# Taking the maximum of weight tile 2 later on VectorE, just before its scale is worked out

### Which function is being tuned?

```
# x (2, 1024, 2048), ctx (2, 2048, 2048), W (2048, 2048), centroids (64, 2048)
q1 = fake_quant(layernorm(x), 8/255, 128);  q2 = fake_quant(ctx, 8/255, 128)
x = x + q1 @ q2
h = layernorm(x)
hits = softmax(h @ centroids.T / 0.1) > 0.01          # per row, per cluster
query_sel = any(hits, axis=1)                         # rows that hit any cluster
row_sel = any(hits, axis=0)[assignments]              # output columns whose cluster is hit
dense = h @ W.T + bias
x = x + where(query_sel[:, None] & row_sel[None, :], dense, 0)
```

### What does the change do?

One call of `max_w` for tile 2 is moved on VectorE: from ahead of the softmax of the second batch to behind the selection, directly ahead of `scale_w(2, 0)`.

```diff
                 scale1(i)
             low(1, NT - 1, 3)
-            max_w(2, 0)
 
             shift_logits(1)
             over_threshold(1)
@@
                     scale_w(o + 2, s)
                     low_w(o + 2, s)
 
+            max_w(2, 0)
             scale_w(2, 0)
             finish(0, 0, range(1))
             low_w(2, 0)
```

### What did one profiled run look like?

How to read it: one execution, slowest core, us unless ns; L and a number is a source line. 1 busy time by engine, 2 the same in 40 slices (tenths; PEclk the granted TensorE clock), 3 DMA queues, 4 the chain that set the end, 5 groups by cost and what they waited for, 6 DMA issues and landing times.

```text
span 991.0 us, 13690 instructions
## 1 busy us (share of the span) xinstructions
PE 937.0 (95%) x4938; PEld 440.9 (44%) x4938; DVE 613.9 (62%) x998; ACT 312.5 (32%) x314; POOL 172.9 (17%) x99
## 2 busy tenths in 40 slices
PE   0589999999999999999999999999999999999998
PEld 0234444444464455444444444444444444444443
DVE  7888666986789999987355353553435444354323
ACT  2456676995935453321101011010110101101000
POOL 0014323781336495000000000000000000000000
PEclk9999999999999999999999999999999999999999
DMA  7887875674612002122112011110211101110000
GB/s 287 311 294 259 306 264 191 220 246 148 231 69 76 10 1 86 43 96 85 38 58 63 32 63 44 52 63 32 63 34 61 63 32 63 37 58 21 32 21 32
DMA packets 32499, 103.80 MB, mean 105 GB/s; under 512 B 5584, under 2 KB 5584, under 8 KB 30288
## 3 DMA queue, kind: packets, MB, share of 16 engines
q1 hardware_dynamic: 32336, 103.32, 29.8%
q0 software_dynamic: 128, 0.02, 0.1%
HBM read 86.53 MB, written 16.79 MB: 104 GB/s over the span
## 4 chain that ended last, share of the span: by engine, by line
PE 81%; DVE 12%; issue 2%; ACT 2%; DMA 1%; DVEq 1%; ACTq 0%; SPq 0%
PE ps L1343 20%; PE ps L1345 20%; PE ps L1344 20%; PE ps L1197 19%; DVE XY L783 2%; DVE XY L836 2%; DVE bnst L715 1%; DMA RC<-in_ctx_t 1%; DVE RX L794 1%; DVE RX L825 1%; DVE R L986 1%; ACT XY L503 1%; DMA XY<-in_x 1%; ACT XY L471 1%; PE ps L1180 0%
## 5 line engine op out<-in xcount | busy, mean ns | idle before, releaser
L1343 PE MATMUL ps<-XY,R 128*128 128x512 f16 x1024 | 388.2, 379 | 2.5 <-DVE XY L836 2.0
L1344 PE MATMUL ps<-XY,R 128*128 128x512 f16 x1024 | 388.1, 379 | 0.0
L1345 PE MATMUL ps<-XY,R 128*128 128x512 f16 x1024 | 388.1, 379 | 0.0
L658 ACT ACTIVATE acc<-ps,rsel,osc 128x512 f32<-128x512 f32 x63 | 48.6, 777 | 471.0 <-PE ps L1345 435.3
L1132 DVE TENSOR_TENSOR acc<-acc,RQ 128x512 f32<-128x512 f32 x63 | 43.4, 689 | 242.4 <-ACT acc L658 242.4
L1343 PEld LDWEIGHTS ps<-XY,R 128*128 128x128 f16 x1024 | 100.3, 98 | 121.4 <-issue 2.4
L1345 PEld LDWEIGHTS ps<-XY,R 128*128 128x128 f16 x1024 | 100.2, 98 | 120.8
L1344 PEld LDWEIGHTS ps<-XY,R 128*128 128x128 f16 x1024 | 100.2, 98 | 118.3 <-issue 0.3
L1197 PE MATMUL ps<-R,RQ 128*128 128x512 f16 x512 | 113.2, 383 | 3.9 <-DVE XY L763 3.3
L372 POOL PARTITION_ALL_REDUCE wst<-wst x14 | 8.2, 583 | 482.7 <-DVE wst L979 471.6
L1197 PEld LDWEIGHTS ps<-R,RQ 128*128 128x128 f16 x512 | 50.3, 99 | 66.8 <-issue 4.8
(11 more groups left out here) (158 smaller groups left out, 835.0 us busy)
## 6 DMA issues: line engine op xcount, KB each, us to landing
RC<-in_ctx_t SPq DMA_DIRECT2D x64, 512.0 KB, 4.6
XY<-in_x SPq DMA_DIRECT2D x16, 1024.0 KB, 7.7
XY<-in_xT SPq DMA_DIRECT2D x32, 512.0 KB, 5.7
out_t<-RQ SPq DMA_DIRECT2D x64, 256.0 KB, 2.0
RC<-in_w_t SPq DMA_DIRECT2D x8, 1024.0 KB, 5.0
R<-in_w_t SPq DMA_DIRECT2D x8, 1024.0 KB, 6.0
RX<-row_stats SPq DMA_DIRECT2D x1, 2048.0 KB, 7.3
RX<-in_cent_t SPq DMA_DIRECT2D x1, 512.0 KB, 4.6
```

Of the source, the lines that this page charges most:

```text
L658: act.activation(t_out[g % 2], ps[banks[s][g]][:, :], ACT.Identity, scale=osc[:, s, :], bias=bcol(o)).then_inc(masked_ready, 1)
L1343: pe.matmul(acc, w_hi[s][:, k, :], hi, start=(k == 0), stop=False)
L1344: pe.matmul(acc, w_hi[s][:, k, :], lo, start=False, stop=False)
L1345: return pe.matmul(acc, w_lo[s][:, k, :], hi, start=False, stop=(k == NK - 1))
```

### What were the times without the change?

| what | value |
|---|---|
| time, median of 3 runs (lowest, highest) | 992.85 us (992.47, 992.95) |
| the profiled execution: its time, its span | 992.85 us, 991.0 us |
| TensorE (PE) busy | 937.0 us, 95% |
| VectorE (DVE) busy | 613.9 us, 62% |
| ScalarE (ACT) busy | 312.5 us, 32% |
| GpSimd (POOL) busy | 172.9 us, 17% |
| share of PE in the chain that ended last | 81% |
| mean granted TensorE clock | 0.997 |

### What did the forecast say?

Behind 384 us TensorE was taken as fed without a gap, losing time only at semaphores. A chain 3.2 to 3.4 us later, less 1.4 us slack, left about 2.0 us: 992.85 + 2.0 = 994.9 us, range 993.6 to 997.5.

### Faster or slower?

New time over old: 1.0109, so slower.

| | before | after |
|---|---|---|
| time, median (lowest to highest) | 992.9 us (992.47 to 992.98, 4 runs) | 1002.5 us (1000.31 to 1004.37, 4 runs) |
| ratio, 95% interval | | 1.0109 (1.0078 to 1.0141) |
| span of the profiled execution | 991.0 us | 1001.4 us |
| its own time | 992.85 us | 1003.27 us |
| mean granted TensorE clock | 0.997 | 0.99 |

A forecast was written before the change was run, and what follows sets the result against it.

The forecast's parts named there:

- Nothing is gained at the reduction's old place: On VectorE before the logits' maximum, which already waited 0.71 us for TensorE: removing the 2.28 us reduction only lengthens that wait.
- The reduction, the all-reduce and the hand-back: Path to VectorE's scale chain: 2.28 + 0.21 + 0.6 to 0.8 + 0.1, so 3.2 to 3.4 us later.
- the slack of 1.4 us: Between the low half of tile 2 ending at 405.15 us and TensorE beginning tile 2 at 406.55; covers part.
- What prepares the first all-reduce: GpSimd's start-up before its all-reduce loop: most likely runs ahead of loop and wait, over by 395 us.
- The 0.21 us that the forecast had read: Delay from a reduction's end to its all-reduce on GpSimd, read as 417.98 against 415.49 + 2.28.
- a risk: GpSimd's all-reduce start-up begins only once its input is there and enters the path: near 1,002 us, one in eight.
- the short stall it expected: TensorE's wait for tile 2 after the slack: 1.8 to 2.0 us, with the semaphore about 2.0.
- The stall reaches the end: TensorE's whole stall at tile 2 adds to the total time: 992.85 + 2.0 = 994.9 us.
- VectorE's lag is absorbed: VectorE runs 3.4 us behind; its later waits for evictions absorb that, and tile 3 is needed 41 us later.

### Why was the prediction wrong?

The main cause of the 1.1% is a library load on GpSimd that the move put into the path. The load is the gap of several us behind two configuration instructions on GpSimd's sequencer. It stands between GpSimd's wait for the reduction and its first all-reduce, so it starts only when the reduction has ended. In the changed kernel the reduction ended at 401.67 us, the load took 5.72 us, and TensorE stood idle 7.37 us. With the library loaded ahead by one extra all-reduce on scratch data, and all else of the changed kernel kept, TensorE waited 1.38 us and the ratio to the kernel before was 1.0017 (0.9996 to 1.0037) instead of 1.0109. With the load alone made late and the reduction left at its early place, TensorE waited 5.32 us and the ratio was 1.0076 (1.005 to 1.0101). The slower clock behind the long wait adds about 2 us, and the moved reduction itself about 1.5.

The Trainium skill's page "GPSIMD Engine Reference", section "Instruction dispatch", says that the first call into freshly loaded code pays about 6 us after the configuration instruction, with nothing in the profile to show for it. Five of this case's traces agree, with 5.6 to 5.8 us from the configuration instruction to the first all-reduce (5.72 in the changed kernel); in the kernel before it was longer, 7.45 us. That the gap is a load of code is read from the instruction's name and from that page; what the runs show is where the gap stands and what takes it off the path.

Point by point, with times counted within each trace from the start of the maximum over the second batch's logits:

- Nothing is gained at the reduction's old place: right. VectorE waited 2.90 us for TensorE's last logit matmul instead of 0.71.
- The reduction, the all-reduce and the hand-back put VectorE's scale chain 3.2 to 3.4 us later, of which the slack of 1.4 us covers a part, and about 2.0 us are left: right as a mechanism and somewhat too large. With the library loaded early, the chain came 13.42 − 10.55 = 2.87 us later than in the kernel before: 2.28 for the reduction, 0.20 to the all-reduce, 0.35 for it (the forecast took 0.6 to 0.8) and 0.04 for the hand-back. TensorE reached tile 2 by 20.07 − 18.53 = 1.54 us later.
- What prepares the first all-reduce runs ahead of the loop and its wait, and is over by 395 us: wrong, and this step sank the forecast. It was argued from later passes that start at once. The 0.21 us that the forecast had read is tile 3's, the second call of the same first pass, and no later pass. The later passes do start soon, but that doesn't show that the preparation stands outside the loop: the configuration instructions stand in it, two for each of seven passes, and the first calls of three later passes of the kernel before began 0.26 to 0.35 us after their reductions. The trace of the kernel before already showed where the first load stood: its configuration instruction ran at 387.7 us, right behind the end of its input at 387.32 and not behind GpSimd's previous work at 384.07, and 7.45 us ahead of the all-reduce.
- The forecast had named this case as a risk: the all-reduce came 7.8 us after its input, and with that start-up in the path the time would be near 1,002 us, at one chance in eight. The mechanism is what happened. That the number fits 1002.5 us so closely is in part luck: the load added 6.0 us and not over 7, and 2.1 us of slower clock, which the risk's price left out, made up for it.
- The granted clock: a term that the sum left out. That did no harm for the short stall it expected, but it did for the long one. In the changed kernel, after 7.37 us of idle time the first ten matmuls of tile 2 took 4.22 us (414.89 to 419.11) where ten at full clock take 2.16. The stretch from tile 2 to the end was 586.51 − 584.45 = 2.06 us longer than in the kernel before, and 34 matmuls of zeros put into the idle time removed that (584.53 us, at a granted clock of 1.00). The wait of 1.38 us, with the library loaded early, brought no dip; the one of 5.32 us, with the load alone late, cost 1.5 us (585.93). Each of these is one trace. The page "TensorE: Matmul & The Clock Gate", Part 1, of the Trainium skill names the two levels, 1.2 and 2.4 GHz, with the lower for an engine that was idle; the starts 0.43 and 0.22 us apart agree.
- The stall reaches the end, and VectorE's lag is absorbed: right. With the library loaded early, VectorE's lag of 2.9 us left nothing behind TensorE's first wait (584.50 us from tile 2 to the end against 584.45).

The sum as the traces give it: TensorE reaches tile 2 later by 26.06 − 18.53 = 7.5 us, of which 1.5 is the moved reduction's with its all-reduce and 6.0 the load's; the clock adds 2.1. Together 9.6 us, as 612.57 − 602.98, the stretches from the logits' maximum to the end, says; the other 0.8 us between the spans lie ahead of that count's start (388.83 against 388.02 us), where VectorE waited for TensorE in both kernels.

### What carries over to other kernels?

Before work that feeds GpSimd is moved to a later place, look for configuration instructions in the view of its line: a load behind a wait is hidden only while the input comes early, and later passes that start at once say nothing about the first. If such a load would fall into a path, one call of the same function on scratch data, ahead of the wait and while nobody needs the engine, can take it out, as it did here. When TensorE will wait for several us, add the slower matmuls behind the wait to the price.

### What did the runs show of the hardware?

- The same load, from the configuration instruction to the first all-reduce, took 5.6 to 5.8 us in five traces and 7.45 us in the kernel before. There it ran alongside the transfer of the row statistics (DMA share 0.50), while in the changed kernel the DMA engines were nearly idle (4 GB/s in that window). But the two early loads, 385.0 to 390.74 us in the changed kernel and 387.3 to 392.88 us in the kernel before, took 5.7 and 5.6 us with that transfer under way as well (DMA share 0.71). What sets the difference stays open; it was not tried.
- A configuration instruction for a library that is already in use costs next to nothing. In the kernel before, the first calls of three later passes, with two such instructions ahead of them, began 0.26 to 0.35 us after the reduction's end; the second calls of the first two passes, with none, 0.20 to 0.21 us.
- The kernels' times spread more in the second series of runs: the unchanged kernel took 992.35 to 998.46 us there (beside the experiments) and 992.47 to 992.98 us in the first. Between the profiled executions, the logits' maximum started anywhere from 386.19 to 391.00 us, while the stretch from there to the first matmul of tile 2 repeated to 0.1 us where the kernels were alike (18.53 and 18.52 us, 26.06 and 25.98).
